# A graph network in ten passes: part of the second graph convolution's own-row arithmetic moves into the first

## The chip, the cores and the metric

The kernel runs on one core of a Trainium2 chip. The metric is the device time of one execution in microseconds (us); the kernel before takes 5683.69 us, the median of three runs (5683.58 to 5686.35).

The engines are named as in the profile: PE (TensorE matmul), PEld (its weight loads), DVE (VectorE), ACT (ScalarE), POOL (GpSimd) and SP (SyncE, which issues the plain transfers). L1242 is line 1242 of the kernel.

## What is computed

Four graph layers, each with a residue and a layer norm, on 100000 nodes of 64 numbers and 50000 edges sorted by destination. The change touches the second layer, two graph convolutions (`L1_gnn`):

```
def gcn_conv(x, W, b, src, dst, num_nodes):
    xw = x @ W
    s, d = src and dst, each followed by arange(num_nodes)    # every node is its own neighbour
    deg = segment_sum(ones, d)
    dis = rsqrt(deg)
    msg = (dis[s] * dis[d])[:, None] * xw[s]
    return segment_sum(msg, d) + b

h   = relu(gcn_conv(x, W1, b1))
out = gcn_conv(h, W2, b2)
x   = layernorm(x + out)
```

With y = dis * (h @ W), one convolution is dis * (sum over incoming edges of y[src] + y[own]) + b. The kernel keeps y in a table in DRAM, so that the neighbours' rows can be gathered from it.

## The kernel before

The nodes are cut into 50 blocks of 2048 (128 partitions of 16 tiles, 64 numbers each), a block into two groups of eight tiles, q = 0 and 1 (a group of a tile in SBUF is 128 x 512 f32). Each pass (a class derived from `Pass`) walks over all blocks; passes follow one another with a barrier, because each gathers from a table that the one before it wrote. Every engine runs its own loop over the blocks, in the order in which its code is written, and waits on semaphores; `u` is the parity of a block and picks one of two buffers.

In each pass with a gather the same work is done for a block:

- POOL (`gather_pool`, L636) issues eight indirect transfers of 128 rows of 256 bytes each into a ring of eight blocks. Before the first and the fifth of them it waits until the half sums of the block two before are done (`LEAD = 3`, L632).
- The 0/1 matrices that place gathered rows (`hot_matrices`) come in one of two ways. In the passes Sage2, Gcn1 and Gin, SP loads them as bytes (512 KB a block, `load_kept`, L961) and ACT widens them (L986). In Gcn2, DVE builds them by comparing two tiles (`one_hots`, L657, two instructions a block of 128 x 2048 each).
- PE (`sums`, L690) multiplies them with the rows: 64 matmuls a block, the sums of a group in one bank of PSUM; the semaphores are `agg0` and `agg1`.

Gcn1 (L1220) then adds the block's own row y1 (DVE L1242, from PSUM), scales by dis (L1246, both inputs in SBUF), transposes (PE L1081), applies bias and relu (ACT L1261), multiplies by the second weights (PE L1087) and scales out of PSUM (DVE L1255) into `store_b`, which SP stores as table y2 (L872). Loads: y1. In a block DVE's order is L1242 (q 0, then q 1), L1246 (both), L1255 (both, of the block before).

Gcn2 (L1293) sums the gathered y2 rows, adds the block's own y2 (L1318, from PSUM), scales by dis (L1322), adds x1, the residue (L1325), and adds the bias row (L1328). Then comes the layer norm: DVE takes row sums (L721) and means (L726), ACT squares with the mean as bias and sums up (L738, 16 instructions a block), takes the root (L756), DVE inverts (L778) and makes the shift (L782), and ACT scales and shifts (`norm_apply`, L762, 16 instructions a block) into `store_a`, which SP stores as x2. Loads: y2 and x1. For a group that is not in `act_groups`, `norm_center` centres the group on DVE (L730) and `norm_out` scales it on DVE (L784); Sage2 and Gin do so with both groups, Gcn2 with none.

Sage2 (L1090), the pass before Gcn1, is of use for comparison: it loads two tables and the bytes of the 0/1 matrices and stores two tables, and on DVE it runs L1135 and L1164 (from PSUM) and L1138, L1141, L730 and L784 (all inputs in SBUF), two of each a block.

The order on SP (`sync_loop`, body): index lists, the loads of the block two ahead once what is named in `consumed` is done, then the stores of this block, each after its signals, then the bytes of the 0/1 matrices four blocks ahead (`load_kept_next`).

Of the kernel before, what the change touches and what calls it, by code (L numbers as in the profile page):

```python
# [34 lines left out]
D = 64  # L35
# [25 lines left out]
def build(nc, z, a, out):  # L61
# [7 lines left out]
    def dram(name, shape, dt=F32):  # L69
        return nc.dram_tensor(name, shape, dt).ap()  # L70
# [45 lines left out]
    def now(uses):  # L116

        return uses + (1 + first[0])

    def before(uses):  # L120

        return uses + first[0]
# [7 lines left out]
    s2_t, n2_t = dram("s2_t", [z.rows, D]), dram("n2_t", [z.rows, D])  # L130
    x1_t, y1_t, y2_t = (dram(n, [z.rows, D]) for n in ("x1_t", "y1_t", "y2_t"))
    x2_t, x3_t = dram("x2_t", [z.rows, D]), dram("x3_t", [z.rows, D])
    msg_t = dram("msg_t", [z.etiles * P, D])
    sums_t, sums2_t = dram("sums_t", [z.rows, D]), dram("sums2_t", [z.rows, H])
    hot_d = dram("hot_d", [z.nb * P, 2 * GT * NT * P // GT], U8)
# [460 lines left out]
    def exists(m):  # L596

        return not isinstance(m, int) or m < NB
# [95 lines left out]
    def group(ap, q, W=D):  # L694

        return ap[:, q * GT * W:(q + 1) * GT * W]

    def tiles3(ap, W=D):
        return ap.rearrange("p (j w) -> p j w", w=W)

    def per_node(table, m, q):

        return table[:, bass.ds(m * NT + q * GT, GT)].unsqueeze(2).to_broadcast([P, GT, D])

    def row(b, W=D, n=GT):

        return b[:, :].unsqueeze(1).to_broadcast([P, n, W])
# [510 lines left out]


    class Gcn1(Pass):  # L1220
        loads = ((y1_t, load_b, D),)
        stores = ((y2_t, store_b, D, ("y0", "y1")),)
        consumed = ("mean0", "mean1")

        def bank(self, u, q):

# [7 lines left out]
        def take_block(self, ve, m, i, u, windows):  # L1234
# [8 lines left out]
            for q in range(2):  # L1243
                ve.wait_ge(S(f"mean{q}"), now(m))
                ve.wait_ge(S(f"tr{q}"), before(m))
                V.tensor_tensor(tiles3(tmp[1][q][:, :]), tiles3(tmp[0][q][:, :]), per_node(dis, m, q), ALU.mult).then_inc(S(f"pre{q}"), 1)  # L1246

        def vector(self, ve, m, i, u, windows):
            V = nc.vector
            self.take_block(ve, *later(m, i, u), windows)  # L1250
            self.hots_ahead(ve, m, u, windows)
            self.stored(ve, i, u)
            for q in range(2):
                ve.wait_ge(S(f"mm{q}"), now(m))
                V.tensor_tensor(tiles3(group(store_b[u], q)), tiles3(ps[4 + q]), per_node(dis, m, q), ALU.mult).then_inc(S(f"y{q}"), 1)  # L1255

        def scalar(self, act, m, i, u, windows):
            for q in range(2):
# [32 lines left out]


    class Gcn2(Pass):  # L1293
        loads = ((y2_t, load_a, D), (x1_t, load_b, D))
        stores = ((x2_t, store_a, D, ("out0", "out1")),)
        consumed = ("mean0", "mean1", "sum0", "sum1")

        def bank(self, u, q):

# [5 lines left out]
                pe.wait_ge(S(f"mean{q}"), before(m - 1))  # L1305

        def pre(self, u):
            return lambda q: (tmp[1], sq)[u][q][:, :]

        def take_block(self, ve, m, i, u, windows):  # L1310
            V = nc.vector
            if not exists(m):
                return
            self.inputs_in(ve, i, u)
            for q in range(2):
                agg = self.sums_here(ve, m, i, u, q, windows)
                ve.wait_ge(S(f"pre{q}"), before(m))
                V.tensor_tensor(tmp[0][q][:, :], agg, group(load_a[u], q), ALU.add).then_inc(S(f"mean{q}"), 1)  # L1318
            for q in range(2):
                ve.wait_ge(S(f"mean{q}"), now(m))  # L1320
                ve.wait_ge(S(f"out{q}"), before(m - 1) if exists_before(m) else before(0))
                V.tensor_tensor(tiles3(self.pre(u)(q)), tiles3(tmp[0][q][:, :]), per_node(dis, m, q), ALU.mult).then_inc(S(f"scaled{q}"), 1)  # L1322
            for q in range(2):
                ve.wait_ge(S(f"scaled{q}"), now(m))
                V.tensor_tensor(tmp[0][q][:, :], self.pre(u)(q), group(load_b[u], q), ALU.add).then_inc(S(f"sum{q}"), 1)  # L1325
            for q in range(2):
                ve.wait_ge(S(f"sum{q}"), now(m))
                V.tensor_tensor(tiles3(self.pre(u)(q)), tiles3(tmp[0][q][:, :]), row(bg2r), ALU.add).then_inc(S(f"pre{q}"), 1)  # L1328
            if exists_before(m):
                norm_out(ve, m - 1, None, (0, 1))  # L1330
            norm_center(ve, m, self.pre(u), (0, 1))

        def vector(self, ve, m, i, u, windows):
            self.take_block(ve, *later(m, i, u), windows)
            if not exists(m + 1):
                norm_out(ve, m, None, (0, 1))
            self.hots_ahead(ve, m, u, windows)

        def scalar_loop(self, act, windows):
            for q in range(2):  # L1340
                norm_square(act, 0, q, self.pre(0), True)
            super().scalar_loop(act, windows)

        def scalar(self, act, m, i, u, windows):
            norm_root(act, m)
            self.stored(act, i, u)
            for q in range(2):
                norm_apply(act, m, q, self.pre(u), store_a[u])
            if exists(m + 1):
                for q in range(2):  # L1350
                    norm_square(act, m + 1, q, self.pre(1 - u), True)

        def front(self, pe, m, i, u, windows):
            if windows:
# [935 lines left out]
```

## Time and profile before

The profiled execution took 5690.94 us, 7.25 us more than the median of the timed runs; the span from its first to its last instruction is 5689.2 us.

| what | profiled execution |
|---|---|
| time, span | 5690.94 us, 5689.2 us |
| busy: PE, PEld | 4874.8 us (86%), 4426.2 us (78%) |
| busy: DVE, ACT, POOL | 3531.4 us (62%), 2906.9 us (51%), 3627.8 us (64%) |
| transfers | 812.14 MB, 143 GB/s over the span |
| Sage2, Gcn1, Gcn2, Gin | about 1925 to 2505, 2505 to 3062, 3062 to 3760, 3760 to 4390 us |

Busy shares are means over passes that differ; so the windows below were laid inside one pass each, clear of its first and last blocks: 2000 to 2450 us (Sage2), 2600 to 3000 us (Gcn1), 3150 to 3650 us (Gcn2), 3850 to 4300 us (Gin). "Idle before" is the time that an engine sat idle ahead of an instruction, with what ended it; "issue" there means that the profile shows nothing it waited for.

### The profile page before, as it was taken

What the parts mean: (1) busy time and instruction counts of PE and PEld (TensorE: products, weight loads), DVE (VectorE), ACT (ScalarE), POOL (GpSimd) and SP (SyncE); (2) the same over time, 40 slices, a digit from 0 to 9 for tenths busy, and PEclk for the clock granted to TensorE, in tenths of its full rate; (3) what the DMA queues carried; (4) which work ended last, traced back from release to release, by engine and by line L of the source; (5) the groups of instructions that cost most, each with busy time, mean ns of one, the idle gap of its engine ahead of it and who ended that gap; (6) DMA issues with size and microseconds to landing.
All of it is one profiled execution on the core that took longest, in us unless ns stands there. A gap on an engine that the chain in (4) does not pass through costs nothing. (4 is left out here: it accounts for less than half of the span.)

```text
span 5689.2 us, 127379 instructions
## 1 busy us (share of the span) xinstructions
PE 4874.8 (86%) x37818; PEld 4426.2 (78%) x37819; DVE 3531.4 (62%) x6596; ACT 2906.9 (51%) x7204; POOL 3627.8 (64%) x3226
## 2 busy tenths in 40 slices
PE   3999999969999799979996676659997799999998
PEld 2888888859999698969996666658886577777776
DVE  4454544547777488853334888847777356655555
ACT  0555555522222488854443888867775244344443
POOL 3544444337877577747776887757663777777772
PEclk9999999989999899989998888879999899999999
DMA  1444444435565577855554444435444222222222
GB/s 32 152 164 166 151 164 166 157 130 201 203 204 201 169 262 261 263 167 176 177 172 119 144 137 142 142 109 154 153 152 118 54 71 73 67 72 71 69 71 55
DMA packets 287987, 812.14 MB, mean 143 GB/s; under 512 B 89636, under 2 KB 90820, under 8 KB 265446
## 3 DMA queue, kind: packets, MB, share of 16 engines
q1 hardware_dynamic: 184998, 691.40, 34.0%
q0 software_dynamic: 102848, 119.09, 11.0%
q8 instruction: 60, 0.98, 0.1%
q14 instruction: 81, 0.66, 0.0%
HBM read 467.70 MB, written 340.81 MB: 142 GB/s over the span
## 5 line engine op out<-in xcount | busy, mean ns | idle before, releaser
L690 PE MATMUL ps_all<-arena 128*128 x22400 | 2702.4, 280 | 425.2 <-DMA arena<-y_t,ix_now 257.9
L690 PEld LDWEIGHTS ps_all<-arena 128*128 128x128 f32 x22400 | 2670.7, 198 | 488.4 <-issue 486.4
L636 POOL DMA_INDIRECT arena<-n_t,ix_now x800 | 932.4, 1166 | 413.9 <-issue 248.2
L636 POOL DMA_INDIRECT arena<-y_t,ix_now x800 | 904.5, 1131 | 349.8 <-issue 253.5
L657 DVE TENSOR_TENSOR arena<-iota,window 128x2048 f32<-128x2048 f32 x402 | 914.3, 2287 | 180.8 <-ACT bytes L1573 174.6
L636 POOL DMA_INDIRECT arena<-x_rows,ix_now x400 | 471.0, 1178 | 553.3 <-PE ps_all L690 436.7
L986 ACT ACTIVATE arena<-bytes 128x2048 f32<-128x2048 uint8 x300 | 562.0, 1903 | 150.6 <-DMA bytes<-hot_d 135.2
L1956 POOL DMA_INDIRECT store_a<-x_t,ix_now x400 | 437.5, 1094 | 219.2 <-issue 120.8
L1956 POOL DMA_INDIRECT store_a<-x_t,ix_dst x400 | 463.2, 1158 | 136.0 <-issue 135.4
L636 POOL DMA_INDIRECT arena<-x_t,ix_now x400 | 404.2, 1011 | 224.8 <-issue 120.8
L1463 PEld LDWEIGHTS ps_all<-w,tp 128*128 128x128 f32 x4000 | 478.9, 192 | 74.0 <-issue 73.2
L1463 PE MATMUL ps_all<-w,tp 128*128 128x128 f32 x4000 | 490.4, 276 | 1.3 <-ACT store_b L1601 0.8
L1549 DVE TENSOR_TENSOR store_a<-ps_all,b1r 128x512 f32<-128x512 f32 x200 | 137.7, 688 | 323.6 <-PE ps_all L1463 323.6
L1695 DVE SCALAR_TENSOR_TENSOR tmp<-ps_all,invdeg,load_a 128x128 f32<-128x128 f32 x800 | 225.2, 344 | 163.5 <-PE ps_all L690 107.7
L1722 ACT ACTIVATE store_b<-ps_all 128x256 f32<-128x256 f32 x200 | 71.7, 384 | 481.0 <-DVE store_a L1708 481.0
L1242 DVE TENSOR_TENSOR tmp<-ps_all,load_b 128x512 f32<-128x512 f32 x100 | 69.2, 692 | 366.5 <-PE ps_all L690 356.7
L2010 DVE TENSOR_TENSOR tmp<-ps_all,bu2r 128x256 f32<-128x256 f32 x200 | 84.9, 425 | 322.1 <-PE ps_all L1463 322.1
L756 ACT ACTIVATE stat<-stat,eps_c 128x8 f32<-128x8 f32 x400 | 102.2, 292 | 344.1 <-DVE stat L770 344.0
L2039 ACT ACTIVATE tp<-ps_all 128x512 f32<-128x512 f32 x300 | 167.0, 590 | 152.6 <-PE ps_all L1458 150.6
L1463 PEld LDWEIGHTS ps_all<-wu,tq 128*128 128x128 f32 x1600 | 202.0, 191 | 51.7 <-issue 47.8
L2095 PE MATMUL ps_all<-tp,wu 128*128 128x512 f32 x400 | 211.6, 611 | 29.0 <-ACT tp L2039 29.0
L1601 ACT ACTIVATE store_b<-ps_all 128x512 f32<-128x512 f32 x200 | 119.4, 597 | 221.8 <-PE ps_all L1463 221.8
(186 smaller groups left out, 7553.8 us busy)
## 6 DMA issues: line engine op xcount, KB each, us to landing
bytes<-hot_d SPq DMA_DIRECT2D x150, 512.0 KB, 7.4
x_t<-store_a SPq DMA_DIRECT2D x150, 512.0 KB
load_b<-x_t SPq DMA_DIRECT2D x150, 512.0 KB
s_t<-store_a SPq DMA_DIRECT2D x50, 1024.0 KB
n_t<-store_b SPq DMA_DIRECT2D x50, 1024.0 KB
load_a<-s_t SPq DMA_DIRECT2D x50, 1024.0 KB
y_t<-store_b SPq DMA_DIRECT2D x100, 512.0 KB
load_a<-x_cols SPq DMA_DIRECT2D x50, 512.0 KB
```

Source lines behind the costliest of these rows:

```text
L636: pool.indirect_dma_start(out=slot_rows(at, W, pitch), out_offset=None, in_=table, in_offset=bass.IndirectOffsetOnAxis(ap=ix_now[:, at:at ...
L657: V.tensor_tensor(hot_matrices(at, q), iota[:, :].unsqueeze(1).unsqueeze(1).to_broadcast([P, 2, GT, P]), window[:, :, bass.ds(m * NT + q * ...
L690: last = pe.matmul(out(j, 2) if wide else out(j, 1), hot_matrices(at, j // GT)[:, k, j % GT, :], both(rows) if wide else rows, start=(k == ...
L756: nc.scalar.activation(stat[:, q, 3, :], stat[:, q, 2, :], ACT.Sqrt, bias=eps_c[:, :], scale=1.0 / D).then_inc(S(f"sd{q}"), 1)
L986: nc.scalar.activation(hot_matrices(self.hot_at(u), q), kept_matrices(u, q), ACT.Copy).then_inc(S(f"hot{q}"), 1)
L1463: last = pe.matmul(bank[:, r * P:(r + 1) * P], lhs[:, r * P:(r + 1) * P], w, start=True, stop=True)
L1549: V.tensor_tensor(tiles3(store_a[u][:, c * 512:(c + 1) * 512], H), tiles3(ps[7], H), row(b1r, H, CT), ALU.add).then_inc(S(f"s1{c}"), 1)
L1601: A.activation(store_b[u][:, c * 512:(c + 1) * 512], ps[6], ACT.Copy).then_inc(S(f"n1{c}"), 1)
L1695: last = nc.vector.scalar_tensor_tensor(tmp[c % 2][q][:, r * P:(r + 1) * P], agg[:, r * P:(r + 1) * P], invdeg[:, bass.ds(m * NT + c * CT ...
L1956: pool.indirect_dma_start(out=self.pairs(u, h)[:, to:to + D], out_offset=None, in_=x3_t, in_offset=bass.IndirectOffsetOnAxis(ap=ix[:, at:a ...
L2039: nc.scalar.activation(tp[s][:, :], ps[2 + s], ACT.Copy).then_inc(S(f"{kind}ev{s}"), 1)
L2095: pe.matmul(ps[4 + s], wu1[:, :], tp[s][:, :], start=True, stop=True).then_inc(S(f"uhid{s}"), 1)
```

## The change

A new table `own_t` holds, for every node, what Gcn2 needs of the node itself: dis * y2 + x1 + bias. Gcn1 writes it, and Gcn2 loads it in place of y2 and x1. In Gcn2 the second group (q = 1) leaves `act_groups`: DVE centres and scales it, and ACT squares it without a bias.

```
@@ class Gcn1(Pass):
-        loads = ((y1_t, load_b, D),)
-        stores = ((y2_t, store_b, D, ("y0", "y1")),)
-        consumed = ("mean0", "mean1")
+        loads = ((y1_t, load_b, D), (x1_t, load_a, D))
+        stores = ((y2_t, store_b, D, ("y0", "y1")), (own_t, store_a, D, ("own0", "own1")))
+        consumed = ("mean0", "mean1", "base0", "base1")
...
+        def residue(self, ve, m, i, u):
+            if not exists(m):
+                return
+            self.inputs_in(ve, i, u)
+            self.stored(ve, i, u)
+            for q in range(2):
+                nc.vector.tensor_tensor(tiles3(group(store_a[u], q)), tiles3(group(load_a[u], q)), row(bg2r), ALU.add).then_inc(S(f"base{q}"), 1)
+
+        def vector_loop(self, ve, windows):
+            self.residue(ve, 0, 0, 0)
+            super().vector_loop(ve, windows)
...
@@ Gcn1.vector, behind the instruction of L1255
+            for q in range(2):
+                ve.wait_ge(S(f"y{q}"), now(m))
+                ve.wait_ge(S(f"own{q}"), before(m))
+                V.tensor_tensor(tiles3(sq[q][:, :]), tiles3(group(store_b[u], q)), per_node(dis, m, q), ALU.mult).then_inc(S(f"loop{q}"), 1)
+            for q in range(2):
+                ve.wait_ge(S(f"loop{q}"), now(m))
+                ve.wait_ge(S(f"base{q}"), now(m))
+                V.tensor_tensor(group(store_a[u], q), group(store_a[u], q), sq[q][:, :], ALU.add).then_inc(S(f"own{q}"), 1)
+            self.residue(ve, *later(m, i, u))
...
@@ class Gcn2(Pass):
-        loads = ((y2_t, load_a, D), (x1_t, load_b, D))
+        loads = ((own_t, load_b, D),)
-        consumed = ("mean0", "mean1", "sum0", "sum1")
+        consumed = ("pre0", "pre1")
...
         def pre(self, u):
-            return lambda q: (tmp[1], sq)[u][q][:, :]
+            return lambda q: (tmp[1], tq)[u][q][:, :]
+
+        def finish(self, ve, m, i, u):
+            self.stored(ve, i, u)
+            norm_out(ve, m, store_a[u], (0,))
...
@@ Gcn2.take_block
-                V.tensor_tensor(tmp[0][q][:, :], agg, group(load_a[u], q), ALU.add).then_inc(S(f"mean{q}"), 1)
+                V.tensor_tensor(tiles3(tp[q][:, :]), tiles3(agg), per_node(dis, m, q), ALU.mult).then_inc(S(f"mean{q}"), 1)
             for q in range(2):
                 ve.wait_ge(S(f"mean{q}"), now(m))
                 ve.wait_ge(S(f"out{q}"), before(m - 1) if exists_before(m) else before(0))
-                V.tensor_tensor(tiles3(self.pre(u)(q)), tiles3(tmp[0][q][:, :]), per_node(dis, m, q), ALU.mult).then_inc(S(f"scaled{q}"), 1)
-            for q in range(2):
-                ve.wait_ge(S(f"scaled{q}"), now(m))
-                V.tensor_tensor(tmp[0][q][:, :], self.pre(u)(q), group(load_b[u], q), ALU.add).then_inc(S(f"sum{q}"), 1)
-            for q in range(2):
-                ve.wait_ge(S(f"sum{q}"), now(m))
-                V.tensor_tensor(tiles3(self.pre(u)(q)), tiles3(tmp[0][q][:, :]), row(bg2r), ALU.add).then_inc(S(f"pre{q}"), 1)
+                V.tensor_tensor(self.pre(u)(q), tp[q][:, :], group(load_b[u], q), ALU.add).then_inc(S(f"pre{q}"), 1)
             if exists_before(m):
-                norm_out(ve, m - 1, None, (0, 1))
-            norm_center(ve, m, self.pre(u), (0, 1))
+                self.finish(ve, m - 1, i + (u - 1), 1 - u)
+                ve.wait_ge(S("out1"), before(m))
+            norm_center(ve, m, self.pre(u), (0,))
...
@@ Gcn2 on ACT
+        def squares(self, act, m, u):
+            norm_square(act, m, 0, self.pre(u), True)
+            norm_square(act, m, 1, self.pre(u), adds=True)
...
         def scalar(self, act, m, i, u, windows):
             norm_root(act, m)
             self.stored(act, i, u)
-            for q in range(2):
-                norm_apply(act, m, q, self.pre(u), store_a[u])
+            norm_apply(act, m, 0, self.pre(u), store_a[u])
             if exists(m + 1):
-                for q in range(2):
-                    norm_square(act, m + 1, q, self.pre(1 - u), True)
+                self.squares(act, m + 1, 1 - u)
```

## Rows read from the trace of the kernel before

**Rows 1.** Windows: length, busy us (x) of PE, PEld, DVE, ACT, POOL; clock, DMA share, GB/s

```profile
2000.00:2450.00 450.00, 413.28 (x3590) 404.09 (x3589) 372.77 (x734) 363.30 (x1558) 339.59 (x325) 1.00 0.80 262
2600.00:3000.00 400.00, 381.92 (x3363) 376.64 (x3361) 143.64 (x228) 189.88 (x152) 296.72 (x304) 1.00 0.55 176
3150.00:3650.00 500.00, 339.35 (x2441) 334.07 (x2439) 432.56 (x688) 427.89 (x1930) 397.31 (x306) 0.83 0.44 141
...
3850.00:4300.00 450.00, 438.00 (x3438) 395.94 (x3438) 353.84 (x674) 325.71 (x452) 308.57 (x304) 1.00 0.49 152
```

**Rows 2.** Waits in Gcn2's window, then POOL's in Gin's (us in total, times, longest)

```profile
PE ps_all L690 <- DMA arena<-y_t,ix_now: 160.5, 37, 10.2
...
ACT store_a L762 <- DVE stat L782: 72.1, 38, 6.0
DVE tmp L1318 <- PE ps_all L690: 65.3, 30, 2.9
...
POOL arena L636 <- PE ps_all L690: 49.4, 39, 2.6
```

**Rows 3.** The gathers as one group: Gcn1, Gcn2, Sage2 (busy, mean ns | idle before)

```profile
L636 POOL DMA_INDIRECT arena<-y_t,ix_now x304 | 297.2, 978 | 103.3 <-issue 98.7 <-DMA arena<-y_t,ix_now 4.3 <-PE ps_all L690 0.3
...
L636 POOL DMA_INDIRECT arena<-y_t,ix_now x306 | 398.4, 1302 | 103.0 <-issue 99.9 <-DMA arena<-y_t,ix_now 3.0
...
L636 POOL DMA_INDIRECT arena<-n_t,ix_now x325 | 341.3, 1050 | 110.7 <-issue 106.8 <-DMA arena<-n_t,ix_now 3.3 <-PE ps_all L690 0.6
```

**Rows 4.** Timeline of Gcn1, DVE and POOL (start us, us)

```profile
2806.91 1.28 DVE L1255 TENSOR_TENSOR store_b<-ps_all,dis 128x512 f32<-128x512 f32 x2
2807.54 0.94 POOL L636 DMA_INDIRECT arena<-y_t,ix_now  x1 [3.37 <-issue]
...
2815.82 1.28 DVE L1246 TENSOR_TENSOR tmp<-tmp,dis 128x512 f32<-128x512 f32 x2
2816.27 1.06 POOL L636 DMA_INDIRECT arena<-y_t,ix_now  x1 [0.30 <-issue]
...
2817.63 0.95 POOL L636 DMA_INDIRECT arena<-y_t,ix_now  x1 [0.30 <-DMA arena<-y_t,ix_now]
```

**Rows 5.** Timeline of Sage2, DVE and POOL

```profile
2202.14 1.28 DVE L1138 TENSOR_TENSOR tmp<-tmp,load_a 128x512 f32<-128x512 f32 x2
...
2202.79 1.45 POOL L636 DMA_INDIRECT arena<-n_t,ix_now  x1 [0.30 <-issue]
```

**Rows 6.** Timeline of Gcn2: L657 and L1322 on DVE, and POOL

```profile
3226.93 4.49 DVE L657 TENSOR_TENSOR arena<-iota,window 128x2048 f32<-128x2048 f32 x2
3227.62 2.42 POOL L636 DMA_INDIRECT arena<-y_t,ix_now  x1 [0.30 <-issue]
...
3312.68 1.28 DVE L1322 TENSOR_TENSOR sq<-tmp,dis 128x512 f32<-128x512 f32 x2
...
3312.97 1.21 POOL L636 DMA_INDIRECT arena<-y_t,ix_now  x1 [0.30 <-issue]
...
3318.18 4.49 DVE L657 TENSOR_TENSOR arena<-iota,window 128x2048 f32<-128x2048 f32 x2
3318.23 3.06 POOL L636 DMA_INDIRECT arena<-y_t,ix_now  x1 [0.30 <-issue]
...
3321.60 1.89 POOL L636 DMA_INDIRECT arena<-y_t,ix_now  x1 [0.30 <-issue]
```

**Rows 7.** Timeline of Gcn2: ACT's sixteen scalings of one block

```profile
3302.18 5.41 ACT L762 ACTIVATE store_a<-sq,stat 128x64 f32<-128x64 f32 x16 [0.36 <-DVE stat L782]
```

**Rows 8.** Timeline of Gcn1: bytes issued, widened, next evacuation; bytes' landing in Sage2

```profile
2809.10 0.33 SPq L961 DMA_DIRECT2D bytes<-hot_d  x1
...
2814.58 3.71 ACT L986 ACTIVATE arena<-bytes 128x2048 f32<-128x2048 uint8 x2 [2.05 <-DMA bytes<-hot_d]
...
2822.36 1.27 ACT L1261 ACTIVATE tp<-ps_all,bg1c 128x512 f32<-128x512 f32 x2 [4.07 <-PE ps_all L1081]
...
bytes<-hot_d SPq DMA_DIRECT2D x40, 512.0 KB, 7.4
```

More of the change, by code:

```diff
@@ L132, in build @@
     x2_t, x3_t = dram("x2_t", [z.rows, D]), dram("x3_t", [z.rows, D])
+    own_t = dram("own_t", [z.rows, D])
     msg_t = dram("msg_t", [z.etiles * P, D])
@@ L1335, in vector @@
             if not exists(m + 1):
-                norm_out(ve, m, None, (0, 1))
+                self.finish(ve, m, i, u)
             self.hots_ahead(ve, m, u, windows)
+        def squares(self, act, m, u):
+            norm_square(act, m, 0, self.pre(u), True)
+            norm_square(act, m, 1, self.pre(u), adds=True)
         def scalar_loop(self, act, windows):
-            for q in range(2):
-                norm_square(act, 0, q, self.pre(0), True)
+            self.squares(act, 0, 0)
             super().scalar_loop(act, windows)
@@ L1346, in scalar @@
             self.stored(act, i, u)
-            for q in range(2):
-                norm_apply(act, m, q, self.pre(u), store_a[u])
+            norm_apply(act, m, 0, self.pre(u), store_a[u])
             if exists(m + 1):
-                for q in range(2):
-                    norm_square(act, m + 1, q, self.pre(1 - u), True)
+                self.squares(act, m + 1, 1 - u)
         def front(self, pe, m, i, u, windows):
```

## The prediction

> **What bounds the kernel now.** The busy shares by window come first [rows 1]; read alone they mislead. A window's blocks are its gathers divided by eight: Gcn1 38 blocks in 400 us, 10.53 us each; Sage2 40.6 in 450 us, 11.08; Gcn2 38.25 in 500 us, 13.07. In Gcn2 the busiest engines are DVE (432.56 of 500 us) and ACT (427.89); the change relieves both, so one would expect a gain. The waits [rows 2] say otherwise. In Gcn2 PE waits 160.5 us for gathered rows, DVE 65.3 us for PE, ACT 72.1 us for DVE: each waits for the one ahead, and the first waits for POOL. POOL waits for nobody: busy and idle make up the whole window [rows 3], and the idle time is 0.30 us ahead of each gather plus a pause every fourteen blocks or so (3.37 us in [rows 4]). Gin is the contrast: there PE sets the pace, and POOL is held by PE 39 times in 38 blocks [rows 2].
>
> So Gcn1, Gcn2 and Sage2 run at the pace at which POOL issues gathers. An undisturbed gather takes 0.945 us with 0.30 us ahead of it [rows 4], eight make 10.0 us a block. What is over comes from stretched gathers: by the means of [rows 3], 8 x (0.978 - 0.945) = 0.26 us a block in Gcn1, 8 x (1.050 - 0.945) = 0.84 in Sage2, 8 x (1.302 - 0.945) = 2.86 in Gcn2; with 0.2 to 0.3 for the pause these give the three block times.
>
> What stretches a gather is in the timelines. One that starts 0.45 us into Gcn1's pair L1246, whose two instructions start 0.60 us apart, takes 1.06 us, and the next starts 1.81 us after the pair's start [rows 4]. One that starts 0.65 us into Sage2's pair L1138, hence 0.05 us into its second instruction, takes 1.45 us [rows 5]. One that starts inside L657 takes 2.42 or 3.06 us, and the one behind it 1.89 [rows 6]. One that starts inside L1255, which reads PSUM, takes 0.94 [rows 4]. So a gather that starts while DVE runs an instruction with two inputs in SBUF waits for the end of that instruction, and the next one can start 1.20 us after that end. Two hits of L657 cost (2.42 - 0.945) + (1.89 - 0.945) = 2.42 to 3.06 us a block, nearly all of Gcn2's 2.86.
>
> The Trainium skill (SBUF — State Buffer, "Who interferes with whom") says that a DVE instruction with two SBUF inputs contends with GpSimd instructions that read SBUF, and these rows agree, as an indirect gather reads its indices there; but the same list reports that a `tensor_tensor` was not seen to stall a DMA from GpSimd, and by that the six new instructions of Gcn1 would cost nothing.
>
> **Gcn1.** Added to DVE a block: two additions of the bias to x1, two scalings of y2, two additions into own; all six have two SBUF inputs. DVE is busy 143.64 of 400 us, 3.8 us a block [rows 1]; 6 x 0.60 = 3.6 us more fit into its idle time, and none lies ahead of what PE waits for (L1246 comes before them in the block, and the next wait for sums is some 2 us shorter). Their price is POOL's. They run as three pairs on end, right behind L1255. Nearest rows for a run of three pairs: Gcn2's L1322, L1325, L1328 stretch one gather by 0.27 us in the block of [rows 6] and none in others; I keep 0.1 us as lower end. Sage2 has four such pairs a block for 0.84 us, 0.21 a pair, 0.63 for three; Gcn1's own pair costs 0.26, 0.79 for three, the upper end. I go through the run: it starts 2.40 us after the start of the pair L1246. A gather held by the first half of that pair is followed by starts at 1.81 and 3.06, so 0.66 into the run, just inside its second instruction: held 0.5 us, the next start falls on a boundary. One held by the second half is followed by a start at 2.40, on the boundary, and one at 3.65, 0.05 inside the third instruction: 0.5 again. I take 0.5, between Sage2's 0.63 and the lower end: 50 x 0.5 = **+25 us** (+5 to +40). The block comes to 11.03 us, near Sage2's 11.08, which carries the same load. PE's 10.05 us a block [rows 1] stay below it.
>
> Transfers: x1 in and own out add 1 MB a block, which makes Gcn1 what Sage2 is now (two tables in, bytes, two out; DMA share 0.80 [rows 1]); PE does not wait for rows there, so they cost nothing while the gathers land in time. On SP the bytes of the 0/1 matrices now stand behind the wait for own; that is a rival below.
>
> **Gcn2.** Removed: four DVE instructions with two SBUF inputs (of L1322, L1325 and L1328 one pair is left), eight scalings on ACT (half of 5.41 us [rows 7]) and one load. Added on DVE: one scaling behind the norm's inverse and one centring right ahead of L657. ACT and DVE get shorter, but they wait for POOL, so nothing of it reaches the end. What counts is again the gathers: the run of three pairs goes (about -0.15), a pair comes behind a PSUM instruction (+0.21, Sage2's price), the single scaling costs half a pair (+0.1). The centring lengthens the run at L657 by 0.6 us: a gather caught x us into it is held to its end, the next one to the end of the first L657, the third to the end of the second, together 2.5 - x, so 1.9 to 2.5; one that starts later is held as now, 2.42 to 3.06. The mean stays; I take 0, with -0.5 and +0.35 as ends. Sum +0.16 x 50 = **+8 us** (-17 to +25).
>
> **The ends of the passes.** Gcn1's last block stores own four instructions after y2 (+2.4 us); Gcn2's last block scales its groups side by side (-2.7 us). Together 0.
>
> The profiled execution, 5690.94 us, would become 5724 us; it stands 7.25 us above the median of 5683.69, so the median becomes **5717 us** (+0.6%). The ends add up to -12 and +65.
>
> **The rivals.** About 0.2% (11 us) is what a measurement of this kernel tells from no change.
>
> *Faster: ACT and DVE set Gcn2's pace,* and POOL only seems busy because they stretch it. For it: their busy times in [rows 1]; against it: their waits lead back to PE and to the gathers [rows 2], and L657 stays. DVE would lose four instructions and gain two of 0.60 us, 1.2 us a block and 60 a pass; with Gcn1's +25, -35 us: 5649. It decides only if POOL waits for sums in Gcn2, which it never does now. Chance 0.09. The Trainium skill (Perfetto Trace Analysis, "Identifying the Most-Contended Engine") takes the engine with the highest occupancy for the bottleneck, and would choose this case.
>
> *No change: the new instructions don't hold gathers,* by falling on boundaries, as Gcn2's run of three pairs mostly does. Then both terms are near zero, 5684. Against it: 0.21 and 0.26 us a pair in Sage2 and Gcn1. Chance 0.13.
>
> *Slower than forecast: late 0/1 matrices in Gcn1.* Today the bytes are issued at 2809.10, ACT widens at 2814.58, 5.48 us later and after waiting for them, until 2818.29, and its next evacuation can start at 2822.36 [rows 8]: 4.1 us to spare. Four instructions and one more issue ahead of the bytes take 2.75 of it; with Sage2's landing of 7.4 us [rows 8] instead of 5.48, ACT would be 0.6 us late, and PE at most that: up to 30 us over the forecast, 5747. It decides once the bytes land over 6.8 us after issue. Chance 0.06.
>
> **The numbers.** The forecast has 0.72, and most of its own range, 5695 to 5745, is slower by over 0.2%: slower 0.63, same 0.08, faster 0.01. The faster rival gives 0.08 to faster and 0.01 to same; the second 0.12 to same, 0.01 to slower; the late matrices 0.06 to slower. Together faster 0.09, same 0.21, slower 0.70. The range runs from 5680, which takes in the no-change case, to 5749, the upper ends of both terms; the faster case lies outside.
>
> **What would show it.** Right: in Gcn1 the gathers' mean rises from 978 to about 1040 ns with POOL's idle time before a gather still 0.30 us, and the stretched ones start inside the new instructions; in Gcn2 the mean stays within 1250 to 1360 ns, ACT's busy share falls by some 3 us a block, and its idle time grows by as much. Wrong: POOL idle behind PE's sums in Gcn2 (then another engine set the pace), a mean below 1000 ns in Gcn1, or ACT waiting for the bytes until PE stops.

## The result, and the profile after

The changed kernel takes 5695.80 us (median of 20 runs), the kernel before 5682.76 us in the 20 runs beside them: a ratio of 1.0023 [1.0017, 1.003], 13 us slower. The forecast was 33 us slower. The profiled execution took 5697.58 us, 6.6 us more than the profiled one of before; that one stands 7 us above its median, this one 2 us, so differences of single profiles come out some 6 us too small here.

Helper lines move by one (the gather is now L637, the sums L691, the 0/1 matrices in Gcn2 L658). In Gcn1 L1243, L1247 and L1270 are the old L1242, L1246 and L1255; L1274 scales y2, L1278 adds into own, L1257 adds the bias to x1. In Gcn2 L1348 scales out of PSUM, L1352 adds the own row, L731 centres and L785 scales the second group, L763 is ACT's scaling of the first.

The windows inside Gcn1 and Gcn2 of the changed kernel (columns as in [rows 1]):

```profile
2600.00:3000.00 400.00, 382.26 (x3347) 377.51 (x3346) 281.82 (x457) 189.27 (x153) 298.97 (x302) 0.99 0.79 274
...
3150.00:3650.00 500.00, 348.81 (x2430) 342.64 (x2431) 378.56 (x563) 291.68 (x1593) 402.99 (x303) 0.83 0.33 100
```

Gcn1's DVE work and its transfers nearly double (143.64 to 281.82 us, 176 to 274 GB/s), and still 302 gathers pass in 400 us where 304 did [rows 1]. In Gcn2 DVE loses 54 us and ACT 136 us of 500, and 303 gathers pass where 306 did: both engines get shorter and the pass does not.

The gathers of each whole pass (400 a pass) as one group; first the kernel before, Gcn1 and Gcn2:

```profile
L636 POOL DMA_INDIRECT arena<-y_t,ix_now x400 | 391.2, 978 | 185.0 <-issue 127.0 <-DMA ix_now<-src_ix 52.7 <-DMA arena<-y_t,ix_now 4.9
...
L636 POOL DMA_INDIRECT arena<-y_t,ix_now x400 | 513.3, 1283 | 164.9 <-issue 126.4 <-DMA ix_now<-src_ix 33.5 <-DMA arena<-y_t,ix_now 4.9
```

then the changed kernel, Gcn1 and Gcn2:

```profile
L637 POOL DMA_INDIRECT arena<-y_t,ix_now x400 | 394.9, 987 | 184.9 <-issue 119.6 <-DMA ix_now<-src_ix 54.3 <-DMA arena<-y_t,ix_now 5.5
...
L637 POOL DMA_INDIRECT arena<-y_t,ix_now x400 | 530.0, 1325 | 166.9 <-issue 117.7 <-DMA ix_now<-src_ix 40.4 <-DMA arena<-y_t,ix_now 8.8
```

Gcn1's gathers grow by 3.7 us in all (978 to 987 ns a gather), Gcn2's by 16.7 us (1283 to 1325 ns). The item "ix_now<-src_ix" is POOL's idle time ahead of the pass. A pass, counted from its first gather to the first of the next, splits into that end and the rest:

| us | Gcn1: pass, its end, rest | Gcn2: pass, its end, rest |
|---|---|---|
| before | 556.9, 33.5, 523.4 | 694.0, 49.3, 644.7 |
| after | 565.9, 40.4, 525.5 | 692.9, 36.3, 656.6 |

So the time went to Gcn1's end (+6.9) and to Gcn2's gathers (+16.7, of which shorter pauses of POOL gave 4.7 back: +11.9 in the rest), and Gcn2's end gave 13.0 back. With Gcn1's rest (+2.1) that is 7.9 us, against 6.6 for the whole profiles. One profile's pass is good to some 5 us only, but the same code ran in several kernels of this study. The changed Gcn1 ran in seven: its pass takes 565.6 to 572.9 us, 568.8 on average, against 555.8 to 557.2, 556.6 on average, in four with the old one. That is +12.2 us, 6.6 of them its end and 5.2 its gathers. The changed Gcn2 ran in two (692.9 and 693.1 us), the old one in four (685.5 to 694.0, 689.7 on average): +3.3 us, made of +20.7 in the gathers, -5.9 in POOL's pauses and -11.5 at the end.

Where the gathers stand in Gcn1 is the timeline of DVE and POOL after the change:

```profile
2815.34 1.28 DVE L1247 TENSOR_TENSOR tmp<-tmp,dis 128x512 f32<-128x512 f32 x2
2816.27 1.17 POOL L637 DMA_INDIRECT arena<-y_t,ix_now  x1 [0.30 <-issue]
2816.54 1.28 DVE L1270 TENSOR_TENSOR store_b<-ps_all,dis 128x512 f32<-128x512 f32 x2
2817.74 0.95 POOL L637 DMA_INDIRECT arena<-y_t,ix_now  x1 [0.30 <-issue]
2817.74 1.33 DVE L1274 TENSOR_TENSOR sq<-store_b,dis 128x512 f32<-128x512 f32 x2
2818.99 0.94 POOL L637 DMA_INDIRECT arena<-y_t,ix_now  x1 [0.30 <-issue]
2818.99 1.33 DVE L1278 TENSOR_TENSOR store_a<-store_a,sq 128x512 f32<-128x512 f32 x2
2820.24 0.94 POOL L637 DMA_INDIRECT arena<-y_t,ix_now  x1 [0.30 <-issue]
2820.24 1.33 DVE L1257 TENSOR_TENSOR store_a<-load_a,bg2r 128x512 f32<-128x512 f32 x2
```

The old pair L1247 still holds one gather (1.17 us). It is held by the second instruction of the pair, and its release puts the next gather on the boundary ahead of L1274. From there each of three gathers starts at the same hundredth of a microsecond as a pair and is not held at all (0.94, 0.95). A gather with its 0.30 us gap comes every 1.25 us, and the pairs now start 1.25 us apart too. One block earlier the start is another, in the same view:

```profile
2805.22 1.28 DVE L1247 TENSOR_TENSOR tmp<-tmp,dis 128x512 f32<-128x512 f32 x2
2805.55 1.17 POOL L637 DMA_INDIRECT arena<-y_t,ix_now  x1 [3.84 <-issue]
...
2807.62 1.28 DVE L1274 TENSOR_TENSOR sq<-store_b,dis 128x512 f32<-128x512 f32 x2
2808.28 1.44 POOL L637 DMA_INDIRECT arena<-y_t,ix_now  x1 [0.30 <-issue]
2808.82 1.28 DVE L1278 TENSOR_TENSOR store_a<-store_a,sq 128x512 f32<-128x512 f32 x2
```

Here the first instruction of L1247 holds a gather, a later one comes 0.66 us into L1274 and is held for 0.5 us, and the pairs start 1.20 us apart. So in step it is DVE that gives way, by 0.05 us a pair, and DVE has time to spare. Over the whole pass, counted from the timeline, a gather starts inside the pair L1274 in 47 blocks: 33 times within 0.02 us of its start and not held, 14 times later and held for 0.5 us. Behind it L1278 holds none and L1257 one: only the first pair of the run costs anything.

In Gcn2 the timeline shows what replaced the old run of three pairs:

```profile
3306.36 1.28 DVE L1352 TENSOR_TENSOR tmp<-tp,load_b 128x512 f32<-128x512 f32 x2
3306.42 1.44 POOL L637 DMA_INDIRECT arena<-y_t,ix_now  x1 [0.30 <-issue]
...
3307.88 0.68 DVE L785 TENSOR_TENSOR store_a<-tmp,stat 128x512 f32<-128x512 f32 x1
...
3308.16 1.21 POOL L637 DMA_INDIRECT arena<-y_t,ix_now  x1 [0.31 <-issue]
...
3310.72 4.49 DVE L658 TENSOR_TENSOR arena<-iota,window 128x2048 f32<-128x2048 f32 x2
3310.93 2.89 POOL L637 DMA_INDIRECT arena<-y_t,ix_now  x1 [0.31 <-issue]
3314.13 1.90 POOL L637 DMA_INDIRECT arena<-y_t,ix_now  x1 [0.30 <-issue]
```

L1352 holds a gather for 0.5 us, the single scaling L785 for 0.27, and L658 holds two, as in [rows 6]. The waits in Gcn2's window:

```profile
ACT store_a L763 <- DVE stat L783: 204.9, 37, 8.0
...
PE ps_all L691 <- DMA arena<-y_t,ix_now: 150.6, 38, 5.6
DVE tp L1348 <- PE ps_all L691: 116.1, 55, 3.2
POOL arena L637 <- issue: 90.0, 279, 2.1
```

The chain of [rows 2] stands: PE waits for rows, DVE for PE, ACT for DVE, and POOL for nobody but itself (the sums that it must have are, by the code, those of the block three before, not two). What ACT was spared it now waits (72 us before, 205 us after).

### The profile page after: what moved, and what is told of

It is laid out like the page before. It is cut to its first block and busy times, and to the rows that moved or that the text cites. A ratio compares the mean times of both kernels' runs of the same rounds, so it can differ in the third digit from the quotient of the medians.

```text
span 5695.8 us, 127534 instructions
## 1 busy us (share of the span) xinstructions
PE 4894.6 (86%) x37818; PEld 4444.6 (78%) x37819; DVE 3652.9 (64%) x6746; ACT 2736.6 (48%) x6804; POOL 3649.0 (64%) x3226
## 5 line engine op out<-in xcount | busy, mean ns | idle before, releaser
L691 PE MATMUL ps_all<-arena 128*128 x22400 | 2722.1, 281 | 414.8 <-DMA arena<-y_t,ix_now 256.5
L691 PEld LDWEIGHTS ps_all<-arena 128*128 128x128 f32 x22400 | 2689.3, 199 | 479.2 <-issue 477.7
L637 POOL DMA_INDIRECT arena<-n_t,ix_now x800 | 934.6, 1168 | 410.2 <-issue 238.8
L637 POOL DMA_INDIRECT arena<-y_t,ix_now x800 | 924.9, 1156 | 351.9 <-issue 237.3
L658 DVE TENSOR_TENSOR arena<-iota,window 128x2048 f32<-128x2048 f32 x402 | 913.6, 2285 | 180.9 <-ACT bytes L1599 174.7
L637 POOL DMA_INDIRECT arena<-x_rows,ix_now x400 | 469.2, 1173 | 551.9 <-PE ps_all L691 435.7
L637 POOL DMA_INDIRECT arena<-x_t,ix_now x400 | 403.1, 1008 | 213.1 <-issue 120.0
L746 ACT ACTIVATE sq<-tmp 128x64 f32<-128x64 f32 x1200 | 286.9, 246 | 11.5 <-DVE tmp L731 11.5
L1088 PE MATMUL ps_all<-wg,tp 128*128 128x128 f32 x1600 | 204.9, 282 | 30.8 <-issue 30.1
```

Of the source, the lines that this page charges most:

```text
L637: pool.indirect_dma_start(out=slot_rows(at, W, pitch), out_offset=None, in_=table, in_offset=bass.IndirectOffsetOnAxis(ap=ix_now[:, at:at ...
L658: V.tensor_tensor(hot_matrices(at, q), iota[:, :].unsqueeze(1).unsqueeze(1).to_broadcast([P, 2, GT, P]), window[:, :, bass.ds(m * NT + q * ...
L691: last = pe.matmul(out(j, 2) if wide else out(j, 1), hot_matrices(at, j // GT)[:, k, j % GT, :], both(rows) if wide else rows, start=(k == ...
L746: last = A.activation(sq[q][:, j * D:(j + 1) * D], tmp[0][q][:, j * D:(j + 1) * D], ACT.Square, accum_out=stat[:, q, 2, j:j + 1])
L1088: last = pe.matmul(bank[:, r * P:(r + 1) * P], lhs[:, r * P:(r + 1) * P], w[:, :], start=True, stop=True)
```

## The experiments

Each ratio is to runs of the kernel before beside it (their median went from 5674.56 to 5683.78 us from one set of runs to another), with its interval; 0.001 is 5.7 us. A difference in us is that of the two medians. Diffs are against the changed kernel unless another is named.

### Gcn1's half and its two parts

The first kernel has the changed Gcn1 and the Gcn2 of before (own is written and not read):

```
@@ Gcn2 as before
-        loads = ((own_t, load_b, D),)
+        loads = ((y2_t, load_a, D), (x1_t, load_b, D))
...
```

> Gcn1 as in the change (own table written), Gcn2 as before (own table not read). In step: the six new instructions and the gathers fall into step, so a gather passes between two of them at next to no cost (0.1 us a block), and the rest of Gcn1's growth is its end, where y2, own and the late load of x1 follow one another (+7 us): +9 us over before, the gathers' mean in Gcn1 near 987 ns. Price by pair, the prediction's term: 0.5 us a block and 2.4 us at the end: +27 us, mean near 1040 ns.

Measured: 1.0021 [1.0012, 1.003], +13 us, 7 to 17: what the whole change costs. The +9 of the "in step" reading lies inside, the +27 of the price by pairs does not.

The second and third kernels split it, both with Gcn2 as before. Transfers alone:

```
-        stores = (..., (own_t, store_a, D, ("own0", "own1")))
-        consumed = ("mean0", "mean1", "base0", "base1")
+        stores = (..., (own_t, store_a, D, ("y0", "y1")))
+        consumed = ("mean0", "mean1")
...
-            self.residue(ve, *later(m, i, u))
```

> As the run before it, but without the six new instructions: x1 is loaded and a table is stored right behind y2, 1 MB a block more; what is stored in own is left over data and nobody reads it. In step: +2 to +5 us, all at the pass's end (the loads and stores queue there), the gathers' mean in Gcn1 at 978 ns. Price by pair: 0, since the transfers are hidden. A third reading, contention: if the transfers delay the gathers, POOL idles longer before gathers and the loss is some 10 us or more.

Measured: 0.9996 [0.9986, 1.0007]. The transfers cost nothing that shows.

Instructions alone:

```
-        loads = ((y1_t, load_b, D), (x1_t, load_a, D))
-        stores = (..., (own_t, store_a, D, ("own0", "own1")))
+        loads = ((y1_t, load_b, D),)
+        stores = (...,)
```

> The six new instructions of Gcn1 alone: neither x1 is loaded nor own stored, the sums are made of left over data and nobody reads them; Gcn2 as before. In step: +3 to +7 us (0.1 us a block and three pairs less one at the end, without a store behind them), mean near 987 ns. Price by pair: +25 us, mean near 1040 ns. Contention by transfers: 0 to +5.

Measured: 1.0027 [1.0018, 1.0037], +15 us, between the two expectations. Its profile puts 7.8 us on Gcn1 (564.7 against 556.9), 6.3 of them in the rest; its gathers' mean is 1004 ns. The same two cases occur, in another mix: L1274 holds a gather in 24 blocks where the changed kernel has 14 (9 to 22 in the other kernels with the changed Gcn1). What sets the mix, and why the timed median shows twice what the profile does, is open.

### Six narrow instructions as three wide ones

If gathers are held by whole instructions, one of 128 x 1024 should hold longer than two of 128 x 512:

```
-            for q in range(2):
-                nc.vector.tensor_tensor(tiles3(group(store_a[u], q)), ...)
+            nc.vector.tensor_tensor(tiles3(store_a[u][:, 0:NT * D]), ...)
...
```

and the same for the scaling and the addition.

> The changed kernel, with Gcn1's six new instructions made three of double width (128x1024, about 1.15 us each): the same work. A gather waits for the end of the instruction it meets: a gather caught waits up to 1.1 us and the next one may meet the third instruction again: 0.5 to 1.5 us a block, so 15 to 70 us over the change, 5710 to 5765, mean in Gcn1 1050 to 1170 ns. Held by the sum of DVE's work, whatever its cut: as the change, 5690 to 5700.

Measured: 1.0026 [1.0016, 1.0037], as the change. Of the expected rise to 1050 to 1170 ns next to nothing came (1001 ns against 987); the timeline of Gcn1 tells why:

```profile
2862.72 0.95 POOL L637 DMA_INDIRECT arena<-y_t,ix_now  x1 [0.30 <-issue]
2862.89 1.23 DVE L1274 TENSOR_TENSOR load_a<-store_b,dis 128x1024 f32<-128x1024 f32 x1
2863.98 0.96 POOL L637 DMA_INDIRECT arena<-y_t,ix_now  x1 [0.30 <-issue]
2864.15 1.22 DVE L1277 TENSOR_TENSOR store_a<-store_a,load_a 128x1024 f32<-128x1024 f32 x1
```

Both come every 1.26 us, and the gather starts 1.09 us into its instruction, 0.14 us ahead of its end, so it is hardly held. Over the pass L1274 holds 16 gathers, for 9.8 us in all, L1277 none and L1256 one. A run of short two-input instructions is not priced by its length: after the first hit it can fall into the gathers' step.

### Gcn2's half: the table without the centring, the centring without the table

The table with both groups left to ACT, as before:

```
-            norm_center(ve, m, self.pre(u), (0,))
+            norm_center(ve, m, self.pre(u), (0, 1))
...
-            norm_apply(act, m, 0, self.pre(u), store_a[u])
+            for q in range(2):
+                norm_apply(act, m, q, self.pre(u), store_a[u])
```

> The change without its last part: Gcn2 reads the own table, and both groups are still centred, squared and scaled by ACT. POOL paces Gcn2: the pair left costs 0.22 us a block against 0.14 for the three pairs before (+4 us a pass), the end of Gcn2 is shorter by two pairs (-3), Gcn1 +9: +10 us over before; mean in Gcn2 near 1293 ns. ACT paces Gcn2: ACT has its old 11.2 us a block and the change 7.7, so this kernel must be slower than the whole change by up to 170 us.

Measured: 0.9999 [0.999, 1.0008]. ACT has all its old work, busy 440.25 of 500 us in Gcn2's window, and the kernel is some 12 us faster than the changed one (+1 against +13); were ACT the bound, it would be slower. Since Gcn1's half costs 13 us and the sum is +1, the table gives about 12 back in Gcn2. There its gathers' mean is 1259 ns, its end 44.0 us.

The kernel before with the second group given to DVE, with the buffers and the wait that this takes, and no own table:

```
-            norm_center(ve, m, self.pre(u), (0, 1))
+            norm_center(ve, m, self.pre(u), (0,))
...
-                norm_out(ve, m - 1, None, (0, 1))
+                self.finish(ve, m - 1, i + (u - 1), 1 - u)
```

> The kernel before with only the second group's centring and scaling moved to DVE; whole L658, no own table. POOL paces Gcn2, and two more instructions with two SBUF inputs stretch gathers by 0.1 to 0.2 us a block, L658 by -0.3 to +0.3 with its new place; DVE, 12.5 us busy of some 13.2 a block, comes near: +0 to +25 us over before, as the whole change stands over the one with the table alone (+13). ACT paces Gcn2: ACT loses 3.5 us a block and the kernel gains 30 us or more.

Measured: 0.9991 [0.9981, 1.0001]. ACT's busy time in Gcn2 falls from 427.89 to 296.99 us of 500, and at most 11 us come of it. DVE's rises from 432.56 to 481.84 us, so this alone would not clear ACT; but POOL still waits for no sums (0.6 us in all, never over its usual 0.3), so DVE did not take the pace over. The gathers' mean is 1280 ns against 1283: no cost either.

### Are the 0/1 matrices the bound?

L658 in Gcn2 cut into four instructions of 128 x 512 each, first in the changed kernel:

```
+        def hot(self, ve, m, u, q, windows):
...
+                n = GT // 4
+                for j in range(0, GT, n):
+                    last = nc.vector.tensor_tensor(hot_matrices(self.hot_at(u), q)[:, :, j:j + n, :], ..., ALU.is_equal)
+                last.then_inc(S(f"hot{q}"), 1)
```

> The changed kernel, with each of L658's two instructions a block in Gcn2 cut into four of a quarter of the columns (128x512, about 0.60 us each). POOL paces Gcn2 and a gather waits only for the end of the instruction it meets: the 2.72 us a block that L658 costs the gathers fall to 0.3 to 0.8, the block comes to about 11 us (DVE 10.4 busy), 95 to 120 us less than the change: 5575 to 5600, gathers' mean in Gcn2 near 1030 ns. ACT or DVE paces Gcn2, or a gather is held by DVE's work whatever its cut: no gain, DVE even 0.4 us a block longer: 5695 to 5715.

Measured: 5570.80 us, 0.9811 [0.9792, 0.983]: **113 us under the 5683.78 us beside it**, the fastest kernel of this study. Its Gcn2, DVE and POOL:

```profile
3305.60 5.03 DVE L1346 TENSOR_TENSOR arena<-iota,window 128x512 f32<-128x512 f32 x8
3306.14 0.96 POOL L637 DMA_INDIRECT arena<-y_t,ix_now  x1 [0.30 <-issue]
3307.41 0.94 POOL L637 DMA_INDIRECT arena<-y_t,ix_now  x1 [0.30 <-issue]
3308.65 0.94 POOL L637 DMA_INDIRECT arena<-y_t,ix_now  x1 [0.30 <-issue]
3309.90 0.94 POOL L637 DMA_INDIRECT arena<-y_t,ix_now  x1 [0.30 <-issue]
```

The eight instructions take 5.03 us where two took 4.49, and four gathers pass at full pace where two were held. The gathers' mean over the pass falls from 1325 to 1010 ns, 126 us in 400 gathers, and the kernel from +13 to -113 us, by as much. That the matrices come sooner is not the cause: in the changed kernel's window PE waits 0.2 us in all for L658. The window:

```profile
3100.00:3550.00 450.00, 350.29 (x2699) 343.11 (x2698) 440.29 (x885) 325.02 (x1769) 339.96 (x338) 0.91 0.39 123
```

338 gathers in 450 us are 10.65 us a block. DVE is now busy for 98% of the window; but PE still waits 95.5 us for gathered rows, and POOL 0.3 us for sums. So POOL's issue still sets the pace, with DVE close behind.

The same cut in the kernel before:

> The same cut in the kernel before. POOL paces Gcn2 until it is freed, then the next bound shows: DVE 11.3 + 0.4 us busy a block and ACT 11.2, with their waits on one another, so 11.7 to 12.5 us a block: 30 to 70 us less than before, 5615 to 5655, and slower than the cut change by 30 us or more: that part is what the change bought on ACT and DVE. DVE's work holds gathers whatever its cut: 5680 to 5705.

Measured: 0.9894 [0.9875, 0.9913], -63 us. Window and waits in Gcn2:

```profile
3150.00:3600.00 450.00, 327.19 (x2470) 319.45 (x2469) 450.00 (x931) 428.88 (x1929) 335.43 (x321) 0.91 0.48 159
```

```profile
PE ps_all L690 <- DVE arena L1316: 106.7, 37, 3.7
```

DVE has no gap left and PE waits for its matrices: POOL freed, DVE is the bound. Here the change is worth 50 us (5620.77 to 5570.80).

The cut into two halves, a dose between:

```
-                n = GT // 4
+                n = GT // 2
```

> The changed kernel, with each L658 of Gcn2 cut into two instead of four (128x1024, about 1.13 us). Both fall into step: a released gather uses its port before DVE's next instruction, which starts about 0.1 us late, and the next gather comes 1.2 us later, at the end of that instruction; so halves do nearly what quarters do: 0.3 to 0.8 us a block of stretch, 5565 to 5590. A gather only waits, DVE never gives way: a gather released at the end of one half starts 0.07 us inside the next but one and is held 1.06 us: one gather in 2.26 us as with whole instructions, no gain: 5680 to 5700.

Measured: 0.9958 [0.9943, 0.9973], -26 us, between both expectations. In its timeline of Gcn2

```profile
3304.18 4.62 DVE L1346 TENSOR_TENSOR arena<-iota,window 128x1024 f32<-128x1024 f32 x4
3304.72 1.50 POOL L637 DMA_INDIRECT arena<-y_t,ix_now  x1 [0.30 <-issue]
3306.52 1.97 POOL L637 DMA_INDIRECT arena<-y_t,ix_now  x1 [0.30 <-issue]
```

a half takes some 1.15 us (4.62 / 4). The first gather starts 0.54 us into the first half and is held to its end; the next can only start at 3306.52, just inside the third half, and is held to the end of that. These gathers still lose 0.55 and 1.0 us, where a whole instruction costs them 0.95 and 1.95 (1.90 and 2.89 above) and the quarters nothing. Over the pass L658 costs the gathers 132 us whole, 86 us in halves and 4 us in quarters.

Another way to be rid of L658: Gcn2's bytes loaded and widened by ACT, as in Gcn1, and both groups centred and scaled by DVE:

```
+        from_kept = True
...
-            norm_center(ve, m, self.pre(u), (0,))
+            norm_center(ve, m, self.pre(u))
```

> The changed kernel, with Gcn2 loading the 0/1 matrices as bytes and widening them on ACT as Gcn1 does (no L658 there), and both groups centred and scaled on DVE. POOL paces Gcn2: without L658 the gathers' mean falls to about 1050 ns as in Sage2, which has the same four pairs; 10.9 to 11.2 us a block: 5575 to 5600. ACT would be busy some 8.1 us, DVE 7 us a block. If the bytes land late, or transfers hold the gathers: 12 us a block and more, 5640.

Measured: 5602.81 us, 0.9861 [0.9842, 0.988]; the forecast of 5575 to 5600 is missed by a little. The waits in Gcn2 name the new bound, ACT's matrices and ACT waiting in turn for DVE's centred group:

```profile
ACT sq L746 <- DVE tmp L731: 145.8, 40, 4.8
...
PE ps_all L691 <- ACT arena L987: 82.5, 29, 4.2
```

### With the gathers freed: what each half is then worth

The quarters with the table alone (the edit of the table without the centring, on top of the quarters):

> The change with L658 in quarters, but both groups centred, squared and scaled by ACT as before the change (the own table stays). With POOL freed, ACT sets the pace of Gcn2: 11.15 us of work a block, so 11.2 to 11.7 a block against 10.65 with the group on DVE: 5600 to 5625, slower than the cut change by 30 to 55 us. If POOL still sets the pace: 5565 to 5580.

The quarters with the centring alone (the edit of the centring without the table, and the quarters, in the kernel before):

> The kernel before with L658 in quarters and the second group centred and scaled by DVE; no own table, Gcn1 as before. DVE, busy without a gap at 11.26 us a block in the cut kernel before, gets one shift less and two instructions of 0.60 us more: 12.3 to 12.6 us a block, 5665 to 5695, slower than the cut kernel before by 45 to 75 us. If POOL sets the pace: 5620 to 5630.

Measured: 0.9891 [0.9876, 0.9906] and 0.9998 [0.9989, 1.0007]. The windows of Gcn2, first of the table alone, then of the centring alone:

```profile
3150.00:3600.00 450.00, 334.76 (x2522) 327.15 (x2521) 367.13 (x787) 434.86 (x1960) 337.05 (x326) 0.90 0.39 115
```

```profile
3150.00:3600.00 450.00, 328.02 (x2240) 323.13 (x2240) 447.59 (x872) 267.23 (x1457) 290.01 (x284) 0.81 0.45 142
```

With the table alone ACT is full (434.86 of 450); with the centring alone DVE is, and 284 gathers pass where 321 did. In both PE waits for the matrices from DVE, 93.3 and 123.1 us; in the first DVE in turn waits 83.6 us for ACT. All eight cases, in us against the kernel before beside them (the rows with the table contain Gcn1's half):

| Gcn2 has | matrices whole | in quarters |
|---|---|---|
| neither | 0 | -63 |
| own table | +1 | -67 |
| centring on DVE | -4 | -3 |
| both (the change) | +13 | -113 |

## Why the prediction was right and wrong

**POOL's issue sets Gcn2's pace: right, and now shown.** The change relieved ACT and DVE, by 136 and 54 us of 500, and the kernel was not faster; ACT relieved at DVE's cost gave nothing that can be measured (the centring alone, 0.9991 [0.9981, 1.0001]); with ACT's full work back the kernel was not slower (the table alone); and the quarters, which leave ACT's work as it is and lengthen DVE's, brought the change from +13 to -113. The faster rival is refuted: POOL never waits for sums in Gcn2's window. The Trainium skill (Perfetto Trace Analysis, "Identifying the Most-Contended Engine"), which goes by the highest occupancy, is not borne out here while gathers are held: before the change POOL is busy 397 of 500 us, below DVE's 433, and is the bound all the same, since its idle time is the 0.30 us ahead of each gather. It is borne out in the kernel before in quarters, where PE waits for DVE, busy all 450 us, and with the table alone in quarters, where ACT is the busiest and the chain of waits ends at it. It is not in the changed kernel in quarters: DVE is busy 440 us and POOL 340, and PE still waits for POOL's rows.

**Gcn1's term: wrong, and this is the step that failed.** "I take 0.5, between Sage2's 0.63 and the lower end: 50 x 0.5 = +25 us." Measured: 8 x (987 - 978) ns = 0.07 us a block, 3.7 us a pass (2.7 to 7.5 in the seven kernels with this Gcn1, 5.2 on average; 10 with the instructions alone). The mechanism, a gather held by DVE, was right; its size was not. The mean below 1000 ns was named ahead as a sign of being wrong, and it came. My walk through the run had two cases. The first, a gather held by the first instruction of the pair, came out as described (0.66 us into the run, held for 0.5), but in 14 blocks only: 14 x 0.5 = 7 us. The second, "on the boundary, and one at 3.65, 0.05 inside the third instruction: 0.5 again", fell: it kept DVE's instructions 0.60 us apart and let the gathers drift against them, while on a boundary DVE's next pair is put off and the two stay in step to the end of the run. That was the case in 33 blocks, at no cost. And the old pair L1247 holds gathers for 3.6 us a pass less than L1246 did (9.8 against 13.3, by the same count), probably since the step moves where they start. 7 less 3.6 is near the 3.7 measured. The lower end (0.1, from Gcn2's own run of three pairs in [rows 6]) was the right row, since that too was a run. Over its whole pass that run holds a gather in 25 of 50 blocks, not in one alone, always in its first pair: 0.15 us a block.

The price by pair was a wrong reading of Sage2, whose 0.84 us a block is not spread over four pairs. Counted over its pass, L1138 costs the gathers 0.30 us a block, L730 0.27, L784 0.21, and L1141, which runs right behind L1138, nothing: 60 gathers start inside it and none is held. The step itself stands in that trace of the kernel before:

```profile
2212.52 1.33 DVE L1138 TENSOR_TENSOR tmp<-tmp,load_a 128x512 f32<-128x512 f32 x2
2212.52 0.95 POOL L636 DMA_INDIRECT arena<-n_t,ix_now  x1 [0.30 <-issue]
2213.77 1.33 DVE L1141 SCALAR_TENSOR_TENSOR tmp<-tmp,load_b 128x512 f32<-128x512 f32 x2
2213.77 0.95 POOL L636 DMA_INDIRECT arena<-n_t,ix_now  x1 [0.30 <-issue]
```

So a run was to be priced by its first pair, at 0.15 to 0.3 us a block, and not by three.

With 4 in place of 25 the forecast's sum is +12, and +13 was measured; so near a hit is luck, since Gcn2's rest came out 4 us higher than its term (11.9 against 8) and the ends 6 us lower than theirs. The wide variant is the second witness. The rival that nothing is held was right in two blocks of three; its time of no change was not, because of the two terms below.

The Trainium skill (SBUF — State Buffer, "Who interferes with whom") has both sides: two SBUF inputs contend with GpSimd's reads, and a `tensor_tensor` was not seen to stall a DMA from GpSimd. The rows decide for the first: L1352 stretches a gather to 1.44 us and L658 to 2.89, and the quarters alone took 63 us off the kernel before. What the rows add is that a gather that comes to a boundary passes (33 of 47 at L1274).

**Gcn2's term: the terms held, the sum was low.** Stretch per block, as eight means less 0.945 us, goes from 2.69 to 3.05 over the pass, +0.36 where +0.16 was forecast. Taking each stretched gather to the instruction that it starts in: the pair L1352 0.27 (forecast 0.21), the single scaling L785 0.13 (0.1), the old run -0.15 (-0.15), and L658 +0.08 (0, with -0.5 and +0.35 as ends). The gathers took 16.7 us more where +8 was forecast, inside its range; that POOL's three pauses in Gcn2 would shorten from 10.6 to 5.9 us in all was not foreseen, and why they did is open. The window's mean came to 1336 ns, within the 1250 to 1360 named ahead.

**The ends of the passes: "Together 0" was -6, out of two larger numbers.** Gcn1's end grew by 6.9 us where 2.4 was reckoned. The last gather of Gcn1 and PE's start on its rows, before:

```profile
3034.19 0.94 POOL L636 DMA_INDIRECT arena<-y_t,ix_now  x1 [0.30 <-issue]
...
3043.33 5.94 PE L690 MATMUL ps_all<-arena 128*128 x32 [5.09 <-DMA arena<-y_t,ix_now]
```

and after:

```profile
3032.99 0.94 POOL L637 DMA_INDIRECT arena<-y_t,ix_now  x1 [0.30 <-issue]
...
3045.88 6.33 PE L691 MATMUL ps_all<-arena 128*128 x32 [5.52 <-DMA arena<-y_t,ix_now]
```

9.1 us become 12.9: beside the added transfers the last rows are used some 4 us later. It is 13.2 with the transfers alone and 8.6 with the instructions alone, so it is the transfers; with the 2.4 reckoned for the store that makes most of the 6.9. Inside the pass the gathers run ahead far enough to hide it (PE waits 4.4 us in Gcn1's window, see below); at the end nothing does. Gcn2's end fell by 13.0 us where 2.7 was reckoned; it is 44.0 with the table alone, 41.8 with the centring alone, against 49.3 and 36.3. In its timeline, from the end of the last gather to PE's start on its rows 8.1 us become 4.6, with one load less (that this is the cause was not tested). From the last evacuation of sums to the last inverse 15.6 become 9.9, as DVE waits there 4.85 us for ACT instead of 9.55. Most of the rest is the shorter scaling that was reckoned.

**Late 0/1 matrices: did not decide, as given the small chance.** ACT's wait for the bytes in Gcn1 rose from 51.0 to 139.2 us, but PE waited 4.4 us in all, and not for ACT. The change's two wait lines of Gcn1's window:

```profile
ACT arena L987 <- DMA bytes<-hot_d: 139.2, 37, 4.8
...
PE ps_all L691 <- DMA arena<-y_t,ix_now: 4.4, 2, 3.4
```

**ACT's spared time: right.** Its busy time fell by 136.2 us in 38 blocks, 3.6 a block (some 3 were named), and its idle time took all of it.

**Open.** The centring costs about 12 us beside the table (1.0023 against 0.9999) and nothing without it. In the profiles most of the difference lies in how L658 meets the gathers: 2.32 us of stretch a block with the table alone, 2.65 with both, against 2.52 with the centring alone and 2.56 before. What sets that phase was not found. The intervals of the ratios are some 4 to 11 us to either side.

## What to carry to other kernels

Where POOL issues gathers back to back, price a DVE instruction by what it does to the gathers, not by its time: a long one with two SBUF inputs (2.3 us here) holds a gather to its end, while in a run of pieces shorter than a gather (0.6 us here) mostly the first one does, because later gathers slip in between. Price such a run by its first piece. Cut such instructions before taking work off engines that only look busy: the change lost 13 us with the long instructions and gained 50 once they were cut. On top of the cut, the table alone gave next to nothing, as ACT was full, and the centring alone lost 60, as DVE was; only both together made room on both engines.

## What the runs showed of the hardware

- Gathers and short two-input DVE instructions fall into step: pairs that otherwise start 1.20 us apart start 1.25 us apart beside gathers of 0.94 + 0.30 us, and instructions of 128 x 1024 in Gcn1 1.26 us apart; the halves of L658, of the same size, did not (1.15 us apart, gathers held 0.55 to 1.0 us). At L1274 the 33 gathers that started up to 0.01 us into a pair passed; the two that started 0.02 and 0.04 us into one waited (1.47 and 1.46 us).
- Added plain transfers (176 to 274 GB/s in Gcn1) delay the use of gathered rows by about 4 us without changing the pace of their issue: from a pass's last gather to PE's start on its rows 8.6 to 9.5 us in the five kernels without them, 11.9 to 13.5 in the nine with them; with the transfers alone the gathers' mean is 976 ns.
- POOL pauses for 1 to 6 us once in 112 gathers, in Sage2, Gcn1 and Gcn2 of every kernel here (in Gcn2 before 1.05, 4.85 and 4.74 us, after 2.02, 2.11 and 1.79). Its cause is open.
